# A selective-scan and expert tower: the second layer norm's root moved ahead of the last decay exponent of a chunk, and two even multiplies in sixteen on VectorE instead of three

**Profile.** How to read it: one execution, slowest core, us unless ns; L and a number is a source line. 1 busy time by engine, 2 the same in 40 slices (tenths; PEclk the granted TensorE clock), 3 DMA queues, 4 the chain that set the end, 5 groups by cost and what they waited for, 6 DMA issues and landing times.

```text
span 902.6 us, 17838 instructions
## 1 busy us (share of the span) xinstructions
PE 703.7 (78%) x5396; PEld 456.7 (51%) x5397; DVE 568.5 (63%) x1060; ACT 473.3 (52%) x799; POOL 499.8 (55%) x435
## 2 busy tenths in 40 slices
PE   3143767786858769687685878799999999999992
PEld 1010123242413324132242666688888888888882
DVE  5999978778696886869876262845533333333330
ACT  3134446656465574555743735477755555555550
POOL 3367778856979788898896123623332322222222
PEclk9995579787887887688785989899999999999996
DMA  6999901101121121212102032455632333322222
GB/s 203 288 275 270 228 23 49 36 12 59 48 65 43 42 71 42 72 42 66 38 22 81 24 112 40 111 129 146 163 52 48 54 52 49 47 47 47 47 23 23
DMA packets 63983, 74.29 MB, mean 82 GB/s; under 512 B 5895, under 2 KB 57646, under 8 KB 63664
## 3 DMA queue, kind: packets, MB, share of 16 engines
q1 hardware_dynamic: 51632, 57.90, 23.1%
q0 software_dynamic: 12288, 15.58, 10.2%
HBM read 31.44 MB, written 43.52 MB: 83 GB/s over the span
## 4 chain that ended last, share of the span: by engine, by line
PE 59%; DVE 12%; ACT 9%; issue 6%; DMA 1%; POOL 0%; POOLq 0%; ACTq 0%; DVEq 0%; SPq 0%
PE bank L1798 7%; PE bank L1799 6%; PE bank L1800 6%; PE ybank L1711 6%; PE pre L1724 4%; DVE weights L1236 4%; PE pre L1823 3%; PE pre L1822 3%; PE pre L1824 3%; PE ybank L1822 3%; PE ybank L1823 3%; PE ybank L1824 3%; PE bank L1653 2%; ACT arena L874 2%; PE bank L1692 2%
## 5 line engine op out<-in xcount | busy, mean ns | idle before, releaser
L772 POOL DMA_INDIRECT out<-arena x64 | 103.0, 1609 | 229.8 <-DVE arena L1523 200.1
L746 POOL TENSOR_TENSOR weights<-weights,arena 128x512 f32<-128x512 f32 x128 | 181.7, 1421 | 46.7 <-DVE weights L1242 31.5
L1798 PE MATMUL bank<-arena,weights 128*128 128x256 f16 x512 | 143.0, 279 | 13.2 <-issue 5.6
L1504 DVE SCALAR_TENSOR_TENSOR arena<-arena 128x512 f16<-128x512 f32 x128 | 87.4, 690 | 88.5 <-ACT arena L953 88.3
L1799 PE MATMUL bank<-arena,weights 128*128 128x256 f16 x512 | 142.4, 278 | 0.0
L949 ACT ACTIVATE arena<-bank 128x512 f32<-128x512 f32 x128 | 76.4, 597 | 125.2 <-PE bank L1800 120.9
L1800 PE MATMUL bank<-arena,weights 128*128 128x256 f16 x512 | 141.9, 277 | 0.0
L874 ACT ACTIVATE arena<-bank 128x504 f32<-128x504 f32 x100 | 59.3, 593 | 106.3 <-PE bank L1653 103.2
L1653 PE MATMUL bank<-arena 64*128 64x256 f16 x256 | 58.4, 315 | 49.6 <-DVE arena L1159 15.2
L1711 PE MATMUL ybank<-weights,sel 128*32 128x512 f32 x512 | 96.6, 839 | 0.0
L1236 DVE TENSOR_TENSOR_SCAN weights<-arena,bank 128x512 f32<-128x512 f32 x58 | 70.1, 1208 | 36.7 <-issue 31.8
(11 more groups left out here) (281 smaller groups left out, 1558.3 us busy)
## 6 DMA issues: line engine op xcount, KB each, us to landing
dispatch_rows<-weights SPq DMA_DIRECT2D x18, 1192.5 KB, 17.9
arena<-in_w SPq DMA_DIRECT2D x64, 256.0 KB, 3.0
arena<-dispatch_rows SPq DMA_DIRECT2D x33, 265.0 KB, 2.9
out<-rows SPq DMA_DIRECT2D x8, 512.0 KB, 3.3
weights<-in_a_log SPq DMA_DIRECT2D x1, 2048.0 KB, 10.4
weights<-level_scratch SPq DMA_DIRECT2D x1, 1024.0 KB, 5.8
out<-arena POOLq DMA_INDIRECT x64, 3.8
weights<-in_w_inT SPq DMA_DIRECT2D x2, 256.0 KB, 3.0
```

The lines of the kernel that those rows point to most:

```text
L746: g.tensor_tensor(pair, pair, c_sb[c % 2].unsqueeze(1).to_broadcast([P, 2, PAIRS]), ALU.mult).then_inc(odd_p, 1)
L772: g.indirect_dma_start(out=out, out_offset=bass.IndirectOffsetOnAxis(tok_i[s][:, k:k + 1], 0), in_=y_sb[s][:, k, :], in_offset=None, compu ...
L1504: v.scalar_tensor_tensor(h_lo[s][:, 2 * b:2 * b + 2, :], g_sb[b].rearrange(pair, j=2), H_UP, h_hi[s][:, 2 * b:2 * b + 2, :], ALU.mult, ALU ...
L1798: mm(o, wh, x_T[s][:, 0, c, :], start=(c == 0), stop=False)
```

**Timings so far.**

| what | value |
|---|---|
| median of 3 runs | 905.22 us (904.58 to 908.73) |
| the profiled execution | 904.33 us, span 902.6 us |
| TensorE matmul busy | 703.7 us (78%) |
| VectorE busy | 568.5 us (63%) |
| GpSimd busy | 499.8 us (55%) |
| ScalarE busy | 473.3 us (52%) |
| granted TensorE clock, mean | 0.869 |
| 205 to 425 us: exponents' table loads (L874) | x8, 10.3 us |
| 205 to 425 us: roots' table loads (L913, L916) | x4 each, 5.1 us each |

**Reference program.**

```python
h = level_emb[levels] * 0.15
# attention part, on u = layernorm(h)
xz = u @ w_in.T + b_in;  x_ssm, z = split(xz);  z = silu(z)
dt = softplus(x_ssm @ w_dt.T + b_dt)
B, C = x_ssm @ w_B.T + b_B, x_ssm @ w_C.T + b_C
for t in range(SEQ):                       # 256 channels x 16 states
    state = exp(A * dt[t]) * state + dt[t] * B[t] * x_ssm[t]
    y[t] = sum_n(state * C[t])
y = ((y + D * x_ssm) * z) @ w_out.T + b_out
pre = y + u
h = h + (pre - mean) / sqrt(var + eps) * gamma + beta      # the first root of a chunk
# expert part, on n = layernorm(h)                         # the second root of a chunk
top 2 of softmax(n @ router_w.T), capacity 1280
h = h + sum_k gate_k * gelu(n @ w1[e_k]) @ w2[e_k]
```

**Modification.** Only the schedule's constants change. On ScalarE the root of the second layer norm (`A_STD2`) goes from step 31 of a chunk, behind the copy of group 15, to step 29, behind the copy of group 14 and so ahead of the exponent of group 15. For its input to be there, VectorE makes h (`S_H`) from step 21 on instead of 23, with the reciprocal of the first deviation one step ahead of it, and the second statistics (`S_STATS2`) from step 23 on instead of 25, with the variance two steps later. SyncE's store of h follows `S_H`. VectorE's even multiplies are those of groups 4 and 12 instead of 4, 9 and 14; GpSimd gets 9 and 14 and gives up 12, so it makes 14 in a chunk.

```diff
-        VEC_EVEN = [4, 9, 14]
+        VEC_EVEN = [4, 12]
...
-        S_GATE, S_STATS1, S_GAMMA, S_H = (23, 7), (12, 13, 14, 15), 16, 23
-        S_STATS2, S_NORM2, S_LOW = 25, 32, 43
+        S_GATE, S_STATS1, S_GAMMA, S_H = (23, 7), (12, 13, 14, 15), 16, 21
+        S_STATS2, S_NORM2, S_LOW = 23, 32, 43
         S_CHOOSE, S_PLACE = 2 * (L_STEP - PG) + 3, 2 * (N_STEP - PG) + 3
-        A_STD1, A_STD2, A_NORM2, A_HIGH, A_LOGITS = 20, 31, 37, 40, 50
+        A_STD1, A_STD2, A_NORM2, A_HIGH, A_LOGITS = 20, 29, 37, 40, 50
```

**Forecast.** At a chunk's end no engine is full and a chain of waits through ScalarE bounds the kernel. 2.5 - 0.5 = 2.0 us a chunk, over six chunk ends 12 us off 905.2, gives 893.5 us, range 886 to 903.

**Outcome.** Run time went up by 0.75%.

The changed kernel took 912.26 us (median of 9 runs, 908.05 to 914.79) against 904.63 us of the kernel before (9 runs, 903.17 to 908.73): 1.0075 times as long, 95% interval 1.0054 to 1.0095. It is 7.6 us slower, where 12 us less were forecast.

What follows compares the result with a forecast made beforehand.

Steps and rivals of the forecast that it cites:

- The root hides behind the wait for TensorE: At a chunk's end, ScalarE's two table loads and root hide in 2.65 us of idle time, gaining about 2.5 us.
- Half of 0.9 us is lost for the layer norm's new place: Ahead of group 12's scan, VectorE's extra updates and statistics cost 0.9 us net; half counted lost, 0.5 us a chunk.
- A multiply less is 0.68 us less for VectorE, and GpSimd has room: VectorE drops one even multiply of 0.68 us ahead of group 12's scan; GpSimd takes one more a chunk and has room.
- A variance that comes late, for 911 us: Before group 15's exponent, VectorE delivers variance late, ScalarE waits, 0.9 us paid on all seven chunks: 911 us; chance slower 0.10.

**Why the prediction was wrong.**

**The main cause.** The even multiplies made the kernel slower, and not the layer norm. The kernel before with nothing changed but the even multiplies (4 and 12 on VectorE instead of 4, 9 and 14) took 911.7 us, as long as the whole change (912.3); with nothing changed but the layer norm and the root it took 902.9 us, a little less than the 904.6 of the kernel before. The multiply of group 9, which the change gives to GpSimd, falls together with VectorE's small routing instructions, and while GpSimd's multiply runs they stand still: in the kernel with the even multiplies alone moved, one instruction of 0.19 us waited 9.4 us in four chunks. With that multiply given back to VectorE in the changed kernel the time was 906.9 us, so of the 9.4 us between 902.9 and 912.3, 5.4 belong to group 9. The other 4.0 belong to the multiply of group 12, which VectorE makes in place of that of group 14: the step from group 12's scan to 13's grew by 1.0 us, and 0.6 came back between those of groups 14 and 15. With the changed kernel's multiply of group 9 cut to 8 of its 504 elements, and VectorE's program untouched, 904.5 us were measured. The instruction that had waited for it took 0.19 us again, but in the trace the others still waited, and a chunk was only 0.3 us shorter. So what each of the even multiplies cost is shown. That the waits are the whole of group 9's part is not, and GpSimd's own time for that multiply was not set apart from them.

**The root hides behind the wait for TensorE: right.** The prediction said that two table loads and a root, 2.5 us, would fit in ScalarE's 2.65 us of idle time ahead of group 15's exponent and take 2.5 us off a chunk. It read the first load as 1.04 us; it takes 1.28, so the three are 2.8 us. With the layer norm's new order, the root at step 31 gave 56.5 us a chunk, and at step 29 gave 54.4: 2.1 us a chunk, 914.8 against 902.9 us. In the changed kernel they fitted by 0.1 us: the second load ended at 268.2 us and TensorE's argument for group 15 came at 268.28. The Trainium skill, in ScalarE: Activation LUTs, What ACT_TABLE_LOAD costs, gives 1283 ns for a load and some 1380 ns of drain beside it, 2.66 us for every switch. The trace has the 1.28 us, but two switches with the root between them took 2.81 us here (272.29 to 275.10), so no drain of that size stands beside a load here, and the measurement decides.

**Half of 0.9 us is lost for the layer norm's new place: the term was mis-sized.** The prediction put two updates of h and two statistics, 1.6 us, ahead of group 12's scan, took off one multiply of 0.68 us, and counted half of the rest as lost. The new order cost 2.0 us a chunk (56.5 with it and the root at its old step, 54.5 before), which took back nearly all that the root's place gave. The prediction added the lengths of the instructions. But the reciprocal of 0.17 us, now at step 20, starts the split of a weight piece 0.1 us later against the scan before it, and the split then took 2.28 us instead of 0.68, in four chunks in a row, as it now waited for the multiply that GpSimd makes behind a scatter. With that reciprocal one step later, and otherwise only the layer norm and the root moved, the split took 0.68 us again, a chunk took 53.6 us instead of 54.4 and the kernel 900.7 us. So about 0.85 us of the 2.0 is this; the other 1.2 us, with the 1.6 us of the layer norm's instructions now ahead of those scans, was not taken apart.

**A multiply less is 0.68 us less for VectorE, and GpSimd has room: the step that failed.** The prediction gave GpSimd one multiply more because it was idle there, and put nothing in its sum for what that multiply does to VectorE. GpSimd had room in its own time, but not in VectorE's. In four chunks of the changed kernel two routing instructions took 13.1 us together instead of 3.2, and VectorE in all was busy for 9 us more with eight multiplies less. The even multiplies cost 1.0 us a chunk with the layer norm moved as well (55.4 against 54.4), and 1.4 without it (55.9 against 54.5). The sum is then -2.1 + 2.0 + 1.0 = +0.9 us a chunk, where -2.0 was forecast. It is what the scans show (54.5 to 55.4), with 6.4 us at the last scan (487.2 to 493.6). In the profiled executions 1.6 us more came behind the last scan, and were not followed up.

**A variance that comes late, for 911 us: near in time by luck, wrong in kind.** This was the prediction's way to a slower kernel: ScalarE waits for VectorE's variance, and the idle time doesn't hold the loads. In the changed kernel, while the scans ran, only the first of the seven second roots waited for its variance, for 2.03 us; in the chunk that ends near 272 us the variance was there at 265.43 and the root's table load ended at 266.67.

**The granted clock is not the cause.** In the profiled executions its mean was 0.869 before and 0.82 after, but 0.834 in the fastest kernel of the study (900.7 us) and 0.863 in the slowest (914.8 us).

**What to carry to other kernels.**

An engine's idle time is no measure of what it can take on: before work goes to GpSimd, look which of VectorE's instructions with two inputs in SBUF run at that place, and count one that meets GpSimd's instruction as lasting to its end. Where the two run side by side, read a short instruction's duration chunk by chunk against its shortest: 1.87 us for one that can take 0.2 is a wait, though the profile counts it as busy. A shift by 0.1 us in such a place made one instruction 1.6 us longer in four chunks in a row and a chunk 0.85 us longer, so an instruction that is added ahead of it is placed by the timeline, and each half of a change is timed by itself.

**What the runs showed of the hardware.**

A VectorE instruction whose two inputs lie in SBUF stood still while GpSimd multiplied from SBUF and ended 0.04 to 0.1 us behind the multiply if it was short: in the changed kernel at 251.65 behind 251.61, and at 255.39 behind 255.30. It goes the other way too: in the kernel with the even multiplies alone moved, a split that began at 258.18 ran in its 0.68 us, and GpSimd's multiply by C that began at 258.34 took 1.64 us instead of 1.26. A small one with a single input in SBUF, the variance, was held up too: 1.06 us at 264.37 instead of 0.16, until just behind the multiply that ran from 264.14 to 265.40. Those with an input in PSUM were not: every large scan took 1.2 us and every update of h 0.44 to 0.48 us, whatever GpSimd did. The Trainium skill, in SBUF — State Buffer, Who interferes with whom, says that a VectorE instruction with two SBUF inputs contends with a GpSimd instruction that reads SBUF, that the one that issues second waits for the whole of the other, and that one with at most one SBUF input is left alone unless it runs in a two-port mode; `tensor_scalar`, the variance's operation, it counts among those that can enter such a mode. For the multiplies the trace agrees.

Beside a scatter a wait can begin before the multiply does. In the changed kernel a small two-input scan started 0.34 us into the scatter's issue, 0.68 us ahead of the multiply behind it, and took 1.87 us, until that multiply was over. A split that started 0.30 us into such an issue, 0.72 us ahead of the multiply, ran in its 0.68 us, and one that started 0.39 us into it, 0.63 us ahead, took 2.28. The issue alone doesn't hold such an instruction up. In the kernel with the even multiplies alone moved, VectorE's multiply of group 12 started 0.75 us into one and ran across its end in 0.66 us, in this chunk and in three others; GpSimd's next instruction had to wait for it:

```profile
263.96 0.99 POOL L756 DMA_INDIRECT dispatch_rows<-payload,slot_i  x1 [0.15 <-issue]
...
264.71 0.66 DVE L1242 TENSOR_TENSOR weights<-arena,weights 128x504 f32<-128x504 f32 x1
...
265.53 1.26 POOL L746 TENSOR_TENSOR weights<-weights,arena 128x512 f32<-128x512 f32 x1 [0.58 <-DVE weights L1242]
```

The same section of the Trainium skill infers that a two-input instruction of VectorE doesn't get in the way of GpSimd's writing of DMA descriptors, as the two need different halves of the shared ports. These rows agree with it. By them the wait goes with the multiply that follows the scatter at once, and it began up to 0.68 us ahead of the multiply's recorded start. Why it began so early was not tried.
